# A mixer between two graph layers: one row tile in other PSUM banks, and four operations in another order

### What is the reference?

```python
def _gat_layer(x, W, a_src, a_dst, b, src, dst, n_nodes):
    h = x @ W
    e = leaky_relu((h @ a_src)[src] + (h @ a_dst)[dst], 0.2)
    w = exp(e - segment_max(e, dst)[dst])
    alpha = w / segment_sum(w, dst)[dst]
    return segment_sum(h[src] * alpha[:, None], dst) + b
...
xn = _layernorm(x)
gnn = _gat_layer(relu(_gat_layer(xn, W1, ...)), W2, ...)
ctx = qkv / (normalizer + 1e-6)        # linear attention of xn
x = x + gnn + (ctx @ Wo + bo)          # the mixer's last product
x = x + ffn(_layernorm(x))             # four experts, one chosen for each node
```

### What was edited?

Four things move. The third row tile (t = 2) writes banks 6 and 7, and the fourth banks 0 and 1. TensorE's turn of the columns `cc` stands behind the first block product of pair 1 (before: ahead of the last block product of pair 0). SyncE issues the loads of the last two query tiles ahead of those of the turned rows, and of the input rows behind them. VectorE's sum `mix_low_left(2)` stands ahead of `att_dve(0)` and of `bias_of_pair(1)`.

```diff
-        MIX_BANKS = (0, 3)
+        MIX_BANKS = (0, 3, 6, 0)
...
                 g2.store_columns(sp)
-                g2.load_rows(sp)
                 sp.wait_ge(mix_p, SINGLE + 7)
                 for t in range(8, 10):
                     load_mT(t)
+                g2.load_rows(sp)
+                for t in range(8, 10):
                     load_x(t)
...
                     dve.wait_ge(mix_p, t + 1)
-                    bank = MIX_BANKS[t % 2]
+                    bank = MIX_BANKS[t]
...
                 mix_high_right(2)
+                mix_low_left(2)
                 g2.att_dve(dve, 0)
                 bias_of_pair(1)
-                mix_low_left(2)
                 mix_low_right(2)
...
                 def mix_tile(t):
                     pe.wait_ge(mld[t], 16)
-                    if t >= 2:
-                        pe.wait_ge(m_b, t - 1)
+                    if t == 3:
+                        pe.wait_ge(m_b, 1)
                     for a in range(2):
-                        last = project_half(mTe[t], M_s, MIX_BANKS[t % 2], a)
+                        last = project_half(mTe[t], M_s, MIX_BANKS[t], a)
...
                     if i:
                         pe.wait_ge(mix_u, 9 * i - 4)
                     else:
-                        pe.wait_ge(m_b, SINGLE - 1)
+                        pe.wait_ge(m_b, SINGLE)
                     mix_product(MIX_A, A11, B11, True, False)
+                    if i == TURN2_PAIR + 1:
+                        pe.wait_ge(es2_Tc, 1)
+                        g2.turn_columns_pe(pe, 5)
                     pe.wait_ge(mix_s, 4 * i + 6)
                     mix_product(MIX_B, S2, mix_T2, True, True)
                     if i:
                         pe.wait_ge(mix_u, 9 * i - 3)
-                    else:
-                        pe.wait_ge(m_b, SINGLE)
                     mix_product(MIX_C, S1, mix_T1, True, False)
...
                     mix_product(MIX_C, S4, B22, False, True)
-                    if i == TURN2_PAIR:
-                        pe.wait_ge(es2_Tc, 1)
-                        g2.turn_columns_pe(pe, 5)
                     pe.wait_ge(mix_u, 9 * i + 3)
                     mix_product(MIX_D, A22, mix_T4, False, True)
```

### What did one profiled run look like?

How to read it: one execution, slowest core, us unless ns; L and a number is a source line. 1 busy time by engine, 2 the same in 40 slices (tenths; PEclk the granted TensorE clock), 3 DMA queues, 4 the chain that set the end, 5 groups by cost and what they waited for, 6 DMA issues and landing times.

```text
span 957.8 us, 11268 instructions
## 1 busy us (share of the span) xinstructions
PE 920.9 (96%) x4248; PEld 647.8 (68%) x4248; DVE 605.6 (63%) x1059; ACT 211.3 (22%) x357; POOL 69.3 (7%) x118
## 2 busy tenths in 40 slices
PE   7999999999899999999999989999999999999995
PEld 7565666666555677878778655587877878566663
DVE  2778865662688695655744478676888877662222
ACT  4110132222244323312221100320302111021120
POOL 1110000000000000000000010000000000323231
PEclk9999999999999999999999999999999999999999
DMA  9983400000410241000000194380220318924430
GB/s 292 354 263 99 1 2 1 1 1 2 167 58 33 87 132 50 32 32 3 34 0 34 54 348 187 131 297 19 79 98 1 98 39 326 355 83 131 118 131 31
DMA packets 42885, 100.60 MB, mean 105 GB/s; under 512 B 8004, under 2 KB 18745, under 8 KB 42576
## 3 DMA queue, kind: packets, MB, share of 16 engines
q1 hardware_dynamic: 31360, 63.25, 21.1%
q0 software_dynamic: 4688, 20.87, 6.4%
q10 hardware_dynamic: 6784, 15.75, 4.4%
HBM read 76.59 MB, written 30.15 MB: 111 GB/s over the span
## 4 chain that ended last, share of the span: by engine, by line
PE 62%; DVE 6%; DMA 2%; issue 2%; ACT 2%; SPq 0%; POOL 0%; DVEq 0%; ACTq 0%; POOLq 0%
PE ps L948 27%; PE ps L1010 12%; PE ps L144 6%; PE ps L2290 5%; PE ps L2268 5%; PE ps L966 3%; DMA mem<-mT_d 1%; PE ps L2252 1%; DMA x_d<-mem 1%; PE ps L2098 1%; PE ps L2177 1%; DVE mem L903 1%; DVE mem L865 1%; ACT mem L889 0%; DVE mem L1688 0%
## 5 line engine op out<-in xcount | busy, mean ns | idle before, releaser
L144 PE MATMUL ps<-mem 128*125 128x384 f32 (+1 forms) x816 | 277.6, 490 | 5.2 <-DVE mem L1698 2.7
L948 PE MATMUL ps<-mem 125*128 125x250 f32 x1200 | 256.6, 374 | 2.8 <-DVE mem L1733 1.9
L948 PEld LDWEIGHTS ps<-mem 125*128 125x128 f32 x1200 | 226.6, 189 | 30.6 <-DVE mem L1733 2.5
L144 PEld LDWEIGHTS ps<-mem 128*125 128x125 f32 x816 | 148.6, 188 | 103.9 <-issue 8.9
L1010 PE MATMUL ps<-mem 128*125 128x384 f32 x336 | 112.0, 488 | 0.1
L1010 PEld LDWEIGHTS ps<-mem 128*125 128x125 f32 x336 | 61.8, 187 | 44.0 <-issue 3.1
L889 ACT ACTIVATE mem<-mem,es 125x250 f32<-125x250 f32 x100 | 42.7, 492 | 146.7 <-DVE mem L903 63.7
L2290 PE MATMUL ps<-mem 128*128 x156 | 53.5, 493 | 1.7 <-DVE mem L1996 1.0
L2268 PE MATMUL ps<-mem 128*128 x156 | 52.4, 485 | 0.0
L456 DVE TENSOR_TENSOR mem<-mem 128x2560 f16<-128x2560 f16 (+1 forms) x50 | 50.9, 1078 | 0.0
L917 DVE TENSOR_REDUCE z_part<-mem 125x250 f32<-125x2500 f32 x10 | 45.8, 4578 | 6.4 <-DMA bg_row<-L_ffn_bg 6.3
(11 more groups left out here) (262 smaller groups left out, 948.9 us busy)
## 6 DMA issues: line engine op xcount, KB each, us to landing
mem<-L_ffn_W SPq DMA_DIRECT2D x8, 1152.0 KB, 11.8
mem<-L_gnn_W SPq DMA_DIRECT2D x3, 2304.0 KB, 21.6
x_d<-mem ACTq DMA_DIRECT2D x10, 384.0 KB, 2.3
xa_d<-mem ACTq DMA_DIRECT2D x10, 384.0 KB, 8.2
mem<-x_d POOLq DMA_DIRECT2D x5, 768.0 KB, 11.7
mem<-xa_d SPq DMA_DIRECT2D x10, 384.0 KB, 3.9
mT_d<-mem SPq DMA_DIRECT2D x10, 375.0 KB, 2.6
mem<-mT_d SPq DMA_DIRECT2D x10, 375.0 KB, 7.5
```

What stands on the lines that cost most here:

```text
L144: last = nc.tensor.matmul(ps[:R, bank + a, 0:HALF + a * more], lhs[:, k, :], w[:, k, a * HALF:(a + 1) * HALF + a * more], start=(k == 0), ...
L948: last = nc.tensor.matmul(ps[:, n, k % 2 * 2 * R:(k % 2 + 1) * 2 * R], x_all[:R, j, k * P:(k + 1) * P], att[:R, j, :], start=(j == 0), sto ...
```

### What were the times without the change?

| | |
|---|---|
| median of three runs | 961.55 us |
| the profiled execution | 959.5 us, its span 957.8 us, granted TensorE clock 0.996 |
| TensorE busy | 920.9 us (96%) |
| VectorE busy | 605.6 us (63%) |
| ScalarE busy | 211.3 us (22%) |
| mixer's products on TensorE | 545 to 622.8 us |
| VectorE's idle time ahead of batch 0's attention sums (L917), until `bg_row` had landed | 6.3 us |

### What was predicted before the run?

TensorE was taken to bound the mixer, only its waits being winnable: 1.65 + 1.8 + 0.7 + 1.9 = 6.0 us, less 0.6 us in layer 2, gives 5.4 us, from 961.55 to 956.2 us; range 953.5 to 959.2 us.

### What happened to the run time?

Change in run time: -0.73%.

The changed kernel takes 954.40 us (median of four runs, 951.88 to 954.77), the kernel before 960.58 us beside it (959.42 to 962.0). The ratio is 0.9927, with a 95% interval of 0.9907 to 0.9947: 6.2 us faster by the medians. (The prediction started from 961.55 us, the median of three of these runs.)

A forecast was written before the change was run, and what follows sets the result against it.

The forecast's parts named there:

- The third row tile in other banks: Mixer row tiles: 2.75 us wait goes, fourth tile's own addition costs 0.95 plus about 0.15 us; net 1.65 us.
- The turn of the columns `cc` one product into pair 1: Mixer, pair 1: TensorE finds `cc` ready by about 2.5 us; removes 1.8 us with the turn's own gap.
- The third pair's wait of 0.69 us for ScalarE's copy: Mixer, third pair: scores start earlier as VectorE's pair 1 runs about 3.4 us earlier; wait goes, 0.7 us.
- Pair 2's sum ahead of the attention: Before the aggregation: sum comes first, attention ends about 0.5 us before TensorE is free; 1.9 us gained.
- 0.6 us taken back in layer 2: Layer 2's weight sums hang on loads starting at the mixer's end, which moves only about 4 us; 0.6 us lost.
- The way to slower: Rows behind query loads land near 616 us, TensorE held until about 628 us; kernel 965 us; slower given 0.04.

### Why was the prediction right, and where it was not?

The prediction took 5.4 us from the time and came to 956.2 us. Measured were 6.2 us less by the medians, 954.4 us, and 5.9 us less between the two traces, read from the mixer's first product on.

The main cause of the outcome is that TensorE, whose products set the time of the mixer, hardly waits there any more: its four waits, 2.75 + 1.68 + 0.69 + 1.89 = 7.01 us, became one of 1.24 us, and the time from the mixer's first product to the aggregation's first ("the stretch") fell from 79.70 to 73.35 us. That the sum of the waits came out near is not luck: they stood one after another on one engine, and all went. What was wrong is how much of that each part does. That this rests on the parts together, and not on any one, the runs show: with the old order of the loads put back alone the stretch was 78.15 us, and with the new order alone in the kernel before 79.10 us, or 77.5 us without a spell of low clock.

**The third row tile in other banks, so that it need not wait 2.75 us for the first tile's addition; forecast 1.65 us net.** Right. From the second tile's start to pair 0's first product it was 579.07 - 552.87 = 26.20 us and is 575.77 - 551.14 = 24.63 us, 1.57 us less; the new wait for the fourth tile's own addition was foreseen at 1.1 us and is 1.24 us. What was not foreseen is a second gain. In two of three traces of kernels that still had the old banks, the granted clock fell after this wait, to 0.60 and 0.62 as a mean over 4 us, which cost 1.56 and 1.69 us. With the old banks put back alone the stretch was therefore 3.03 us longer, and 1.35 us without the low clock. In the trace of the kernel before the clock did not fall, so this gain is not in the 6.35 us, but it may be in the medians.

**The turn of the columns `cc` one product into pair 1, forecast 1.8 us.** Right in size: with the turn put back alone, TensorE waited 1.68 us again and the stretch was 1.83 us longer. But the prediction booked it as a term of its own, and it is not one. The same turn with the old order of the loads lengthened the stretch by 1.63 us: banks and sum alone gave 76.52 us, and with the turn beside them it was 78.15 us.

**The third pair's wait of 0.69 us for ScalarE's copy, which stands behind the first scores, forecast to go because VectorE's pair 1 runs earlier and no longer meets 2.16 us of waiting for the last queries.** It went. The mis-sized step is the order of the loads inside this term: it was priced as part of 0.7 us, and it measured 4.80 us in the changed kernel. The later turn makes the rows later, and with the old order the queries queue behind the rows. With the late turn they land 9.7 us after their issue, when TensorE has been waiting 2.56 us and VectorE 5.83 us for them, and the copy costs 1.55 us more. With the early turn and the old order they take as long, 9.8 us, but are issued 2.0 us earlier (48.86 us after the mixer's first product instead of 50.90), so VectorE waits 2.35 us and TensorE not at all for them, only 0.88 us for the copy. With the queries first they land in 3.6 us and nobody waits. The total came out right since all four parts were made together. For the other three alone the same reasoning would have given 1.65 + 1.8 + 1.9 = 5.35 us, and the stretch fell by 1.55 us, from 79.70 to 78.15 us.

The Trainium skill, "DMA: Bandwidth & Descriptors", section "Two DMAs through the same engine are not ordered", says that within one queue of one DMA engine descriptors start in order. These traces agree: the queries took 9.6 and 9.7 us to landing behind the rows, 3.6 us ahead of them.

**Pair 2's sum ahead of the attention, so that the aggregation need not wait 1.89 us for it; forecast 1.9 us.** Mis-sized: with the sum put back behind the attention the stretch was 1.12 us longer, with a wait of 0.97 us. The rest of the 1.89 us had gone by itself, as the queries, the scores and the attention came earlier: with the new order of loads alone in the kernel before, the same wait had already fallen to 0.97 us.

**0.6 us taken back in layer 2, because loads there start at the mixer's end, which moves by less than the aggregation's start.** Right. From its first product on the mixer ends 4.3 us earlier and the aggregation starts 6.35 us earlier. VectorE's weight and row sums there stand behind its wait for one of these loads, 6.9 us instead of 6.3. TensorE waits 0.78 us for the row sums, and from the aggregation's start to the end of the span it is 0.47 us longer. With the sum put back behind the attention this wait went, and of 1.12 us lost in the stretch 0.5 us were left at the end.

**The way to slower, that the rows behind the queries land near 616 us and hold the scores.** It did not come. Its 616 us come out only if the 9.6 us that the two query loads had needed behind the rows are added twice; ahead of the rows both landed in 3.6 us. The first rows took 5.7 us instead of 4.3 and were there about 599 us (593.3 us, their issue, and 5.7 us). The scores started at 604.3 us, released by VectorE and not by the rows.

What stays open is the part of the measured 6.2 us that the traces' 5.9 us do not hold. The interval of the ratio, 0.9907 to 0.9947, covers 5.1 to 8.9 us, and how often the clock falls after the third tile's wait in runs that were not profiled is not known. The run times do not tell: the two profiled executions with this fall took 958.62 us, the slowest of its kernel, and 957.29 us, below the median of its kernel.

### What carries over to other kernels?

Moving a producer later to spare the busiest engine a wait moves everything queued behind it in the same DMA queue: look at what else that queue carries and who needs it first, and load that first. Price the parts of such a change in pairs, since one part can cost time alone and pay with another. Compare traces from a mark just ahead of the change, not by their spans: here 1.72 us of 7.6 us came from before that mark.

### What did the runs show of the hardware?

A wait of some 2.5 us on TensorE can cost more than itself. After waits of 2.59 and 2.47 us for the third tile's bank the granted clock was 0.62 and 0.60 as a mean over 4 us, a mixture of the lower level, 1.2 GHz, with the full 2.4 GHz, and the next 48 matmuls took 1.69 and 1.56 us longer. In the kernel with the banks put back, the first matmul behind the wait took 973 ns, where the median is 485, and single weight loads there (start, duration) took 0.33 us, where the median is 187 ns:

```profile
565.72 0.33 PEld L144 LDWEIGHTS ps<-mem 128*125 128x125 f32 x1 [0.31 <-issue]
```

It does not always happen: the 2.75 us wait in the trace of the kernel before and the 2.56 us wait for the queries kept the clock at 1.00, and so did all waits under 2 us in these mixers. The clock also fell with no wait ahead of it, in two of the eight traces: between 72 and 80 us in that of the kernel before (0.69 and 0.89 as means over 4 us each) and in that of the kernel with the old order of the loads put back (0.76 and 0.81). Both times this was right after 24 matmuls with only two columns, and twelve wide ones took 5.81 us instead of 4.12; the other six traces have the same matmuls and no fall.

The Trainium skill, "TensorE: Matmul & The Clock Gate", section "HAM oscillation — how this bites in real kernels", says that idle gaps between bursts of matmuls, if they are long enough, send TensorE back to the lower clock. Here it fell after waits of 2.59 and 2.47 us and not after waits of 2.75 and 2.56 us, so in these traces the length of the wait alone does not decide it.
